# Expert blocks ordered by chunk, with the combine placed among them, on one Trainium2 core

## What was changed

Four things are changed together. The table orders the blocks by the group of chunks in which a block's first row was counted, for which `counted` now keeps a column for each group (new steps on VectorE and three small sets of matmuls). The fetch of a chunk's results and the store of its sum stand at fixed iterations of the block loop, which is written out, and four chunks (12 to 15) are left for after it; GpSimd does the weighting and adding of the first twelve. Four buffers in place of two hold results for the scatter. In the gate the second pick moves into the gaps of the next chunk's weighing, and the ranks go behind the spread matmuls, in another PSUM bank.

```diff
+NEEDED = [(TOP * CT * (GATED[GATE_OF[c]][-1] + 1) + NE * (BLK - 1)) // BLK for c in range(NC)]
+FETCH_AT = [min(n, NB) + 6 + c % 2 for c, n in enumerate(NEEDED)]
+STORE_AT = [n + 4 for n in FETCH_AT]
+LATE = [c for c in range(NC) if STORE_AT[c] > NB + 2]
+SUM_AT = {(c, i): FETCH_AT[c] - 1 + c % 2 + i // 2 for c in range(NC) if c not in LATE for i in range(4)}
...
         def over_blocks(engine, body):
...
+            for b in range(-3, NB + 3):
                 body(b, b % 8, lambda d: 0 <= b + d < NB)
...
+            def fetch(c):
+                u, n = c % 4, min(NEEDED[c], NB)
+                for b in range(n - 4, n):
+                    sp.wait_ge(s_ysc[b % 4], sent(b))
+                wait(sp, s_acc, c - 3)
                 for j in range(TOP):
                     sp.dma_start(comb[u][:, j, :].rearrange("p (t c) -> p t c", t=TPC),
...
+            def load_and_combine(b, u, inside):
+                load_block(b, u, inside)
+                for c in range(NC):
+                    if c not in LATE and STORE_AT[c] == b:
+                        store(c)
+                for c in range(NC):
+                    if FETCH_AT[c] == b:
+                        fetch(c)
+
+            over_blocks(nc.sync, load_and_combine)
+            for c in range(NC):
+                if FETCH_AT[c] > NB + 2:
+                    fetch(c)
+            for c in LATE:
                 store(c)
...
+            def sum_step(c, i):
...
+                if i == 0:
+                    pool.wait_ge(s_comb[c % 4], 32 * (c // 4) + 32)
+                elif i > 1:
+                    pool.wait_ge(s_sum, 3 * c + i)
+                if i < TOP:
+                    part = (first, second)[i]
+                    G.tensor_tensor(part, part, view(weight, TT, NT * i + c * TPC, [1, TPC], [0, C]), ALU.mult
+                                    ).then_inc(s_sum, 1)
+                elif i == 2:
+                    G.tensor_tensor(first, first, second, ALU.add).then_inc(s_sum, 1)
+                else:
+                    G.tensor_tensor(rows, rows, first, ALU.add).then_inc(s_acc, 1)
+
+            def experts_and_sums(b, u, inside):
+                experts(b, u, inside)
+                for (c, i), at in SUM_AT.items():
+                    if at == b:
+                        sum_step(c, i)
+
+            over_blocks(nc.gpsimd, experts_and_sums)
...
-                wait(pe, s_slot, SLS * (sum(cs[-1] <= n - 3 for cs in GATED) - 1) + 1)
...
-                    if g in (2, 3) and c - 2 in ENDS_WITH:
-                        ranks(ENDS_WITH[c - 2], g == 2)
...
+                if c - 2 in ENDS_WITH:
+                    ranks(ENDS_WITH[c - 2], c)
                 if inside(1):
                     scores(c + 1)
...
+                def second_picks(g):
+                    if picked is not None and g < 4:
+                        for i in ((1,), (2,), (3, 4), (5, 6))[g]:
+                            gate_pick(picked, 1, i)
...
                 if inside(0):
-                    weigh(c, par, slots_between)
+                    weigh(c, par, second_picks)
...
                 if inside(2):
                     products(c + 2, par, 0)
+                if picked is not None:
+                    slot_step(picked, 0)
+                    slot_step(picked, 1)
                 if inside(1):
                     softmax_less_max(c + 1)
+                if picked is not None:
+                    slot_step(picked, 2)
                 if inside(2):
                     products(c + 2, par, 1)
+                if picked is not None:
+                    for i in range(3, SLS):
+                        slot_step(picked, i)
...
                 if gated is not None:
-                    gate_pick_all(gated, 0)
+                    first_picks(gated)
                 if inside(1):
                     softmax_lower(c + 1)
-                if gated is not None:
-                    gate_pick_all(gated, 1)
...
             def evacuate(b, par, e):
                 dve.wait_ge(s_y, b + 1)
-                wait(dve, s_ysc[par], sent(b - 2, par))
+                if b >= 4:
+                    dve.wait_ge(s_ysc[b % 4], sent(b - 4))
                 V.scalar_tensor_tensor(
-                    ys[par][:, :, :], bank[5 + par][:, 0:BLK].rearrange("p (k c) -> p k c", k=SPT),
+                    ys[b % 4][:, :, :], bank[5 + par][:, 0:BLK].rearrange("p (k c) -> p k c", k=SPT),
```

More of the change, by code:

```diff
@@ L68 @@
 GTILES = 2 * TPC
+NGR = len(GATED)
+SEGS = NGR * NE
+NEEDED = [(TOP * CT * (GATED[GATE_OF[c]][-1] + 1) + NE * (BLK - 1)) // BLK for c in range(NC)]
[3 more added lines that the diff above has]
+SUM_AT = {(c, i): FETCH_AT[c] - 1 + c % 2 + i // 2 for c in range(NC) if c not in LATE for i in range(4)}
+ROUND_UP = 2.0 ** 23
 def view(t, parts, offset, *dims, part0=0):
@@ L182, in tower @@
         chosen = sb("chosen", [TT, GTILES, NE], F16)
-        counted = sb("counted", [TT, NE], F16)
+        counted = sb("counted", [TT, NGR + 1, NE], F16)
         fresh = sb("fresh", [TT, NE], F16)
@@ L188, in tower @@
         tb_n = sb("tb_n", [TT, NE])
[L189 to L196, removed]
+        tb_id = sb("tb_id", [SEGS, NB])
+        tb_upto = sb("tb_upto", [SEGS, SEGS])
+        tb_expert = sb("tb_expert", [1, SEGS])
+        tb_m = sb("tb_m", [SEGS, 2])
+        tb_new = sb("tb_new", [SEGS, 1])
+        tb_end = sb("tb_end", [SEGS, 1])
+        tb_start = sb("tb_start", [SEGS, 1])
+        tb_vals = sb("tb_vals", [SEGS, 3])
+        tb_has = sb("tb_has", [SEGS, NB])
         tb_e = sb("tb_e", [1, NB])
-        tb_s = sb("tb_s", [1, NB])
         tb_u = sb("tb_u", [1, NB])
@@ L218, in tower @@
         act_lo = [view(chan, C, 2 * FB + i * FB + FB // 2, [1, FB // 2]).bitcast(F16) for i in range(2)]
-        ys = [view(pool_mem, 128, 4 * SPT * ROW + 2 * BLK + i * SPT * C, [C, SPT], [1, C]) for i in range(2)]
+        ys = [view(pool_mem, 128, 4 * SPT * ROW + 2 * BLK + i * SPT * C, [C, SPT], [1, C]) for i in range(2)] + \
+             [view(bias, 128, i * SPT * C, [C, SPT], [1, C]) for i in range(2)]
         comb = [view(qk[1], TT, NW // 2 + i * TOP * TPC * C, [TPC * C, TOP], [1, TPC * C]) for i in range(4)]
@@ L328, in tower @@
         s_ev = sem("s_ev")
-        s_ysc = [sem(f"s_ysc{i}") for i in range(2)]
+        s_ysc = [sem(f"s_ysc{i}") for i in range(4)]
         s_comb = [sem(f"s_comb{i}") for i in range(4)]
@@ L354, in over_blocks, with sent @@
         def over_blocks(engine, body):
-            def fixed(b):
+            for b in range(-3, NB + 3):
                 body(b, b % 8, lambda d: 0 <= b + d < NB)
[L358 to L370, removed]
+        def sent(b):
+            return 16 * SPT * (b // 4 + 1)
         def wait_alone(eng, semaphore, value):
@@ L409, in tower @@
         N_GCONST = 25
-        TABLE = 15
+        TABLE_NEW, TABLE_HAS, TABLE = 6, 12, 18
         RANKS = 320
@@ L521, in load_block @@
                                  ).then_inc(s_xb[buf], 16)
-            over_blocks(nc.sync, load_block)
-            def fetch(c, u):
+            def fetch(c):
[3 more added lines that the diff above has]
+                wait(sp, s_acc, c - 3)
                 for j in range(TOP):
@@ L574, in _ @@
                    allow_small_or_imprecise_dtypes=True).then_inc(s_gconst, 1)
-            G.iota(tb_thr[:, :, :], pattern=[[0, NE], [BLK, MAXB]], base=0, channel_multiplier=0,
+            G.iota(tb_expert[:, :], pattern=[[0, NGR], [1, NE]], base=-NE, channel_multiplier=0,
                    allow_small_or_imprecise_dtypes=True).then_inc(s_gconst, 1)
@@ L584, in _ @@
             G.memset(before[:, :], 1.0).then_inc(s_gconst, 1)
-            G.memset(counted[:, :], 0.0).then_inc(s_gconst, 1)
-            G.memset(tb_tri[:, :, :], 1.0).then_inc(s_gconst, 1)
+            G.memset(counted[:, :, :], 0.0).then_inc(s_gconst, 1)
+            G.memset(tb_upto[:, :], 1.0).then_inc(s_gconst, 1)
             G.memset(pad[:, :, :], 0.0).then_inc(s_gconst, 1)
@@ L602, in _ @@
                                pattern=[[1, TT]], channel_multiplier=-1).then_inc(s_gconst, 1)
-            pool.affine_select(out=tb_tri[:, :, :], in_=tb_tri[:, :, :], compare_op=ALU.is_ge, fill=0.0, base=0,
-                               pattern=[[1, NE], [-1, NE]], channel_multiplier=0).then_inc(s_gconst, 1)
+            pool.affine_select(out=tb_upto[:, :], in_=tb_upto[:, :], compare_op=ALU.is_ge, fill=0.0, base=0,
+                               pattern=[[1, SEGS]], channel_multiplier=-1).then_inc(s_gconst, 1)
             pool.wait_ge(s_gconst, N_GCONST)
@@ L678, in experts @@
                             out=results, out_offset=bass.IndirectOffsetOnAxis(ap=ids[(u - 2) % 4][:, k:k + 1], axis=0),
-                            in_=ys[u % 2][:, k, :], in_offset=None,
-                            bounds_check=TOP * NTOK - 1, oob_is_err=False).then_inc(s_ysc[u % 2], 16)
-            over_blocks(nc.gpsimd, experts)
+                            in_=ys[(u - 2) % 4][:, k, :], in_offset=None,
```

(128 more changed lines are left out.)

18 lines of the change are left out of this document (2 added, 16 removed).

## The computation

```python
# 32 x 252 = 8064 tokens of 128 channels; 8 experts of 128 -> 512 -> 128
h = h + attention(layernorm(h))          # 16 heads of 8, window of 13 keys, relative bias
xf = layernorm(h).reshape(8064, 128)
probs = softmax(xf @ Wg + bg)
_, top_idx = top_k(probs, 2)
comb = probs * mask(top_idx)
for e in range(8):
    y = gelu(xf @ W1[e] + b1[e]) @ W2[e] + b2[e]
    out = out + comb[:, e:e + 1] * y
h = h + out
```

## The kernel as it stood

| | |
|---|---|
| median of 3 runs | 832.72 us (831.55 to 835.12) |
| profiled execution, its own time | 831.94 us |
| span of its trace | 830.2 us |
| busy: TensorE, VectorE, ScalarE, GpSimd | 633.5, 635.9, 414.7, 539.1 us |
| granted TensorE clock, mean | 0.881 |
| VectorE's wait for the spread matmuls (line 801) before line 1365 | 32.0 us in 128 instructions |
| chain that ended last, share by engine | PE 45%, DVE 22%, issue 11%, POOL 7%, ACT 7% |

### One profiled run, no edit

How to read it: one execution, slowest core, us unless ns; L and a number is a source line. 1 busy time by engine, 2 the same in 40 slices (tenths; PEclk the granted TensorE clock), 3 DMA queues, 4 the chain that set the end, 5 groups by cost and what they waited for, 6 DMA issues and landing times.

```text
span 830.2 us, 17245 instructions
## 1 busy us (share of the span) xinstructions
PE 633.5 (76%) x5057; PEld 417.5 (50%) x5058; DVE 635.9 (77%) x1284; ACT 414.7 (50%) x924; POOL 539.1 (65%) x520
## 2 busy tenths in 40 slices
PE   7965568889888889888889873049999999999000
PEld 3543125546535555445555443027877878787000
DVE  4657578898988988988899784238888888888265
ACT  3467435434555344555432333037777777777243
POOL 6468514556967878886887877716777777777200
PEclk9987579999989999998999997569999999999655
DMA  6444100000000000000000151522333333331597
GB/s 188 130 137 152 52 0 1 1 1 3 25 26 27 24 14 17 26 27 26 20 17 17 48 217 39 129 72 80 94 89 87 86 90 93 81 91 36 130 263 205
DMA packets 79301, 59.43 MB, mean 72 GB/s; under 512 B 8638, under 2 KB 73767, under 8 KB 78736
## 3 DMA queue, kind: packets, MB, share of 16 engines
q1 hardware_dynamic: 66800, 41.15, 17.7%
q0 software_dynamic: 10848, 16.81, 6.9%
q10 hardware_dynamic: 1600, 0.81, 0.4%
HBM read 31.80 MB, written 28.30 MB: 72 GB/s over the span
## 4 chain that ended last, share of the span: by engine, by line
PE 45%; DVE 22%; issue 11%; POOL 7%; ACT 7%; SPq 5%; DMA 3%; DVEq 0%; POOLq 0%; ACTq 0%
DVE qk L1326 8%; PE banks L800 5%; DVE chan L1365 5%; PE banks L801 5%; POOL slots L635 4%; PE banks L784 3%; PE banks L917 3%; PE banks L933 3%; PE banks L931 3%; PE banks L918 3%; PE banks L919 3%; PE banks L935 3%; PE banks L755 2%; POOL results L677 2%; SPq L528 2%
## 5 line engine op out<-in xcount | busy, mean ns | idle before, releaser
L647 POOL TENSOR_TENSOR chan<-chan 128x504 f32<-128x504 f32 (+1 forms) x96 | 153.4, 1618 | 83.2 <-DVE chan L1365 80.6
L677 POOL DMA_INDIRECT results<-pool_mem,ids x147 | 154.6, 1052 | 77.2 <-issue 47.0
L1365 DVE TENSOR_TENSOR chan<-banks,v 128x819 f32<-128x819 f32 x128 | 125.9, 1007 | 34.5 <-PE banks L801 32.0
L800 PE MATMUL banks<-p_hi,head_expand 128*128 128x504 f16 (+1 forms) x256 | 96.9, 379 | 55.1 <-issue 47.4
L635 POOL DMA_INDIRECT slots<-xrow,idx x96 | 95.3, 992 | 29.3 <-issue 25.6
L1186 ACT ACTIVATE chan<-banks,cols 128x384 f32<-128x384 f32 x196 | 103.8, 581 | 18.7 <-PE banks L919 7.9
L1589 DVE SCALAR_TENSOR_TENSOR chan<-chan 128x384 f16<-128x384 f32 x196 | 105.2, 557 | 4.5 <-ACT chan L1193 1.0
L1326 DVE TENSOR_TENSOR qk<-banks,k 128x2772 f32<-128x2772 f32 x32 | 97.0, 3035 | 8.1 <-ACT q_copy L1089 8.1
L931 PE MATMUL banks<-qk,chan 128*128 x588 | 102.5, 219 | 0.9 <-DVE chan L1589 0.8
L933 PE MATMUL banks<-qk,chan 128*128 x588 | 102.2, 219 | 0.0
L935 PE MATMUL banks<-qk,chan 128*128 x588 | 102.0, 219 | 0.0
(11 more groups left out here) (217 smaller groups left out, 1418.9 us busy)
## 6 DMA issues: line engine op xcount, KB each, us to landing
pool_mem<-slots SPq DMA_DIRECT2D x49, 198.0 KB
qk<-results SPq DMA_DIRECT2D x32, 252.0 KB
pool_mem<-in_L_ffn_W_dram SPq DMA_DIRECT2D x16, 256.0 KB, 3.0
w_halves<-pool_mem SPq DMA_DIRECT2D x32, 128.0 KB, 2.1
out_dram<-tokens SPq DMA_DIRECT2D x16, 252.0 KB
qk<-in_x_dram SPq DMA_DIRECT2D x15, 256.0 KB, 3.2
qk<-w_halves SPq DMA_DIRECT2D x1, 3072.0 KB, 11.7
results<-pool_mem,ids POOLq DMA_INDIRECT x147
```

Of the source, the lines that this page charges most:

```text
L647: G.tensor_tensor(into, into, more, ALU.add).then_inc(s_add, 1)
L677: pool.indirect_dma_start(out=results, out_offset=bass.IndirectOffsetOnAxis(ap=ids[(u - 2) % 4][:, k:k + 1], axis=0), in_=ys[u % 2][:, k, ...
L800: nc.tensor.matmul(dst, lhsT, p_hi[:, j0:j0 + nj, :], start=True, stop=False)
L1365: V.tensor_tensor(view(pv, C, SUB * g, [CT, KS], [1, SUB]), by_key(4 + 2 * (g % 2)), view(v[par], C, LP * b + SUB * t, [1, KS], [1, SUB]), ...
```

## Timing with the edit

Change in run time: +3.7%.

The kernel after takes 863.69 us (median of 4 runs, 862.05 to 865.19) against 832.13 us before, a ratio of 1.0373 (95% interval 1.0337 to 1.0408): 31.6 us slower, and outside the forecast range of 820 to 852 us.

The account below looks back on a forecast made before the run. TensorE set the pace of the expert stage, with GpSimd nearly as full; from the added sums on, GpSimd was to set it. Sum: 832.7 - 39 + 48 - 6 = 836 us, range 820 to 852.

Parts of the forecast that it names:

- The direction: Whole kernel: slower at chance 0.45, faster 0.30, same 0.25.
- The combine taken out of the end: After the last scatter: twelve of sixteen chunks move into the block loop, leaving some 15 us instead of 54, 39 back.
- GpSimd's sums between the blocks: Blocks 18 to 47: 48 added GpSimd operations, about 62 us, make GpSimd set the pace, costing about 48 us.
- The moved ranks and second picks: Attention: they fill VectorE's waits for the spread matmuls, gaining about one us per pair of chunks, 6 us in all.
- The strongest way to the other side: Blocks and gate: sums overlap better, scatters fall to 0.97 us, gate gives 12 us; about 820 us, no separate chance.

## Looking back

### Why the prediction was wrong

The change made the kernel 31.6 us slower (832.1 to 863.7 us). The main cause is in the gate: the second pick's last operation was moved to a place where it waits for an addition on GpSimd. With the old gate put back alone the kernel took 836.3 us, 27 us less; with the second pick only one gap earlier, so that it ends ahead of that addition, 841.3 us, 22 us less. The additions on GpSimd between the blocks and the shorter end, the other large effects, nearly cancel: without the gate's part the change costs 3 us.

- **The direction** (slower, held likelier than faster) came out by luck, for another reason than the one forecast. The forecast of 836 us with a range of 820 to 852 is 28 us too low. The gate is off by 33 us (6 us of gain forecast, 27 us of loss measured); the blocks and the end together, forecast 9 us slower, came out 3 us slower.
- **The combine taken out of the end, forecast 39 us back.** Right: from the start of the last scatter to the end it was 55.4 us and is 11.4 us, 44 us back, 5 more than forecast.
- **GpSimd's sums between the blocks, forecast 62 us of GpSimd and 48 us of time.** Right in mechanism and size. The 48 operations take about 57 us (24 at 1058 ns, 12 at 1396, 12 at 1287), and from the first scatter to the last the kernel takes 45 us more. The rest fitted into time that GpSimd had free there: its waits for VectorE behind the first scatter fell from 11.7 to 3.0 us. The forecast's own sum had two slips: it went by 3.9 us of scatters a block where its rows give 4.1, and 33 times 3.9 plus 62 is 191, not 192. With 4.1 the 48 us would have been 53; 45 were measured. With the sums cut to one channel of 128, 38 of these went; with GpSimd kept busy by scatters that write nothing instead, all came back (865.9 us). So GpSimd's own time sets the pace there.
- **The moved ranks and second picks, forecast 6 us of gain in all.** This is the step that failed: this part cost 27 us. The forecast counted the gaps in which VectorE waits for the spread matmuls (32.0 us in the attention) as places that could be filled for nothing. It looked at VectorE and TensorE, and not at what GpSimd does at that time. Behind the fourth of a chunk's eight weighings (VectorE's products of the spread probabilities and the values) GpSimd starts to add the weighed groups, 2.33 us for the first addition. The second pick's last step has two inputs in SBUF, starts 0.08 us behind it and lasts until it is over: 2.31 us in place of 0.22, in seven chunks, 14.6 us. The next weighing waits, TensorE stands still for 2.41 us, and the granted clock, 1.00 ahead of the pause, is 0.50 behind it. Before the change the second pick's last step ran 4.4 us or more ahead of GpSimd's next addition, and took 0.22 us. VectorE's wait for the spread matmuls, the number that was to shrink, grew from 32.0 to 44.8 us; with the second pick one gap earlier it is 36.1. So the 22 us that the collision cost are in the main these 14.6 us, in which VectorE is held, and the 8.7 us that it then waits longer for the spread matmuls.
- **The ranks put ahead of the scores, with the steps that follow them**, which the forecast did not price apart, cost about 3.4 us: with the second picks back in their old place and the ranks in the new one the kernel took 839.7 us, against 836.3 us with both back. What in this place costs them was not tested.
- **The strongest way to the other side, 820 us**, asked for sums that overlap better, shorter scatters and 12 us of gain from the gate. None of the three came: the sums cost 45 us, the scatters took 1.07 us (1.05 before), and the gate lost.

That it is the collision, and not some other cost of the new place, is shown in the kernel before: three operations of 0.22 us each, whose result nobody reads, put behind the fourth weighing, made it 16 us slower (849.5 us), since the last of them began 0.10 us behind GpSimd's addition and lasted 2.3 us; at most 4.6 us of the 16 are the operations' own time. One such operation in the same place cost nothing (833.8 us), since it began 0.17 us ahead of the addition.

The Trainium skill, "SBUF — State Buffer", section "Who interferes with whom", says that a VectorE instruction with two SBUF inputs contends with a GpSimd instruction that reads SBUF, and that "Issue order, not op shape, decides who blocks." The traces of the attention agree: 2.31 us behind the start of GpSimd's addition, 0.22 us ahead of it, and the weighings, which have one input in PSUM and only one in SBUF, take 1007 ns before and 1006 after. In the block stage the order of the starts in the trace did not decide every case, as the last part shows.

### What to carry to other kernels

A gap in one engine's timeline is free only if nothing that it shares with another engine is taken at that time: before a VectorE operation is moved into a gap, read what GpSimd runs there, and whether the operation has two inputs in SBUF (in the block stage some with one were slowed as well). Keep such operations well ahead of a long GpSimd instruction, not just behind its start; here a move of one gap, to 1.2 us ahead of it, was worth 22 us. Such a wait does not show as idle time: look for a small operation whose mean has grown, here from 225 to 2309 ns. And where a change adds work to an engine that is nearly as full as the bottleneck, its issue time counted in, price that work in full: 57 us of GpSimd gave 45 us of time, since GpSimd had only some 12 us of waiting there before.

### What the runs showed of the hardware that was not expected

- In the attention a difference of 0.14 us in the start decides: 0.04 us ahead of GpSimd's addition an operation of VectorE took 0.22 us, 0.10 us behind it 2.33 us. The wait is for what is left of the addition that runs: `hit`, a step of the gate with two inputs in SBUF, started 0.73 us behind the start of an addition of 1.26 us in six of seven chunks and took 0.67 to 0.69 us; in the kernel before it started 2.0 us behind the start of one of 2.33 us in six of seven, and took 0.45 us. It ended 0.15 us behind the addition's end each time.
- In the block stage operations of VectorE that started ahead of GpSimd's were held too. The one below takes 555 ns without the sums; it starts 0.37 us ahead of two multiplications of GpSimd and ends behind both. A copy of three elements that started 0.54 us ahead of an addition took 1.86 us. There GpSimd comes from a scatter, in the attention from a wait; whether that is the reason is not shown.

```profile
709.30 2.85 DVE L1646 SCALAR_TENSOR_TENSOR chan<-chan 128x384 f16<-128x384 f32 x1
709.67 2.06 POOL L700 TENSOR_TENSOR qk<-qk,weight 126x512 f32<-126x512 f32 x2
```

- A wait of 2.1 us in VectorE becomes a pause of 2.41 us in TensorE, and the granted clock is 0.50 right behind it, 1.00 right ahead of it; TensorE is busy all the time behind the pause, and in the stretch from 422 to 426 us the clock is 1.00 again.
- In the block stage operations with one input in SBUF are slower as well: the copies of the three elements of each row list took 543 ns on average in the kernel after, 185 ns before, and 166 ns where GpSimd issued scatters in place of most of the sums' work; a tensor_scalar of 128x384 took 475, 366 and 365 ns, and the operation with two inputs above 689, 557 and 555. So beside GpSimd's indirect DMAs these three groups take what they took before the change, and beside its long tensor operations more.
